# Where three pieces of work stand in a fused graph layer and expert layer: scatters, xhat tiles, first statistics

### Which function is being tuned?

```python
def _L0_gnn_ref(node_features, adj_matrix, W, b):
    degree = jnp.sum(adj_matrix, axis=-1)
    d_inv_sqrt = jnp.power(degree, -0.5)
    d_inv_sqrt = jnp.where(jnp.isinf(d_inv_sqrt), 0.0, d_inv_sqrt)
    norm_adj = adj_matrix * d_inv_sqrt[:, :, None] * d_inv_sqrt[:, None, :]
    transformed = jnp.einsum('bnf,of->bno', node_features, W) + b
    return jax.nn.relu(jnp.einsum('bnm,bmo->bno', norm_adj, transformed))

def _L0_ffn_ref(x, W1, b1, Wg, bg, Wd, bd):
    xf = x.reshape(-1, orig_shape[-1])
    H = jax.nn.gelu(xf @ W1 + b1, approximate=False)      # 128 -> 512
    probs = jax.nn.softmax((H @ Wg + bg) / TEMP, axis=-1)  # 8 experts
    assign = jnp.argmax(probs, axis=-1)
    out = jnp.zeros_like(xf)
    for e in range(Wd.shape[0]):
        y = H @ Wd[e] + bd[e]
        sel = (assign == e)[:, None]
        out = out + jnp.where(sel, probs[:, e:e + 1] * y, 0.0)
    return out.reshape(orig_shape)

x = x + _L0_gnn_ref(_layernorm(x, axis=-1), adj, L0_gnn_W, L0_gnn_b)
x = x + _L0_ffn_ref(_layernorm(x, axis=-1), L0_ffn_W1, ...)
```

### What does the change do?

`scattered_by` adds one scatter instead of two to the three of each of the iterations 30, 31 and 32, so that four tiles are scattered there in place of five; the three tiles left follow later, one in front of each store. `DVE_TILES` is 1 in place of 2: VectorE forms one xhat tile of a group and ScalarE three. The tile that is new to ScalarE stands ahead of `logits_copy`, and behind `adj_copy` as long as there is no group `three`. In the first iteration of VectorE, `x_statistics` of group 1 stands ahead of its `degrees` in place of behind.

```diff
-DVE_TILES = 2
+DVE_TILES = 1
...
 def scattered_by(c):
 
-    even = 3 * (min(c, JOIN - 1) - 3) + 2 * max(0, min(c, JOIN - 1) - (GROUPS - 3))
+    even = 3 * (min(c, JOIN - 1) - 3) + max(0, min(c, JOIN - 1) - (GROUPS - 3))
...
             def body(k, c):        # ScalarE
                 nxt, cur, one, two, three = (group(k, c + d) for d in (1, 0, -1, -2, -3))
+                if nxt and three:
+                    normalize1(nxt, 1)
                 if three:
                     logits_copy(three)
                 if nxt and not two:
                     adj_copy(nxt)
+                if nxt and not three:
+                    normalize1(nxt, 1)
...
             def normalize_tile(g, t):        # VectorE
+                if t >= DVE_TILES:
+                    return
...
                 list_early(c, 1)
+                if three_on and c == A_FIRST - 1:
+                    x_statistics(three_on)
                 if three_on:
                     degrees(three_on)
                 list_early(c, 2)
-                if three_on:
+                if three_on and c > A_FIRST - 1:
                     x_statistics(three_on)
```

### What does the profiler show before the change?

How to read it: one execution, slowest core, us unless ns; L and a number is a source line. 1 busy time by engine, 2 the same in 40 slices (tenths; PEclk the granted TensorE clock), 3 DMA queues, 4 the chain that set the end, 5 groups by cost and what they waited for, 6 DMA issues and landing times.

```text
span 493.5 us, 14633 instructions
## 1 busy us (share of the span) xinstructions
PE 478.3 (97%) x3400; PEld 399.2 (81%) x3401; DVE 420.6 (85%) x1953; ACT 342.3 (69%) x725; POOL 361.1 (73%) x408
## 2 busy tenths in 40 slices
PE   6899999999999999999989999999999999999995
PEld 6777877777777777787658999999999999999995
DVE  5999999999999999999958887777777777777773
ACT  2588988988998898898766555555555555555551
POOL 3535877887887878787877777787877865665666
PEclk9999999999999999999999999999999999999999
DMA  8449244244234234201244443333333322322111
GB/s 218 115 128 258 85 116 119 72 114 120 69 111 120 78 102 121 79 23 34 76 117 108 101 104 93 96 91 102 112 106 100 89 80 83 83 80 76 46 43 32
DMA packets 68808, 48.15 MB, mean 98 GB/s; under 512 B 8963, under 2 KB 64391, under 8 KB 68752
## 3 DMA queue, kind: packets, MB, share of 16 engines
q1 hardware_dynamic: 58832, 29.66, 24.4%
q0 software_dynamic: 8416, 17.52, 10.2%
q10 hardware_dynamic: 1504, 0.35, 0.4%
HBM read 29.35 MB, written 18.60 MB: 97 GB/s over the span
## 4 chain that ended last, share of the span: by engine, by line
PE 47%; POOL 35%; issue 13%; DVE 2%; DMA 1%; ACT 0%; SPq 0%; POOLq 0%; ACTq 0%; DVEq 0%
POOL table L464 18%; POOL pow_out L443 10%; PE ps_h L652 6%; PE ps_h L654 6%; PE ps_h L653 6%; PE ps_a L666 6%; PE ps_f L666 6%; PE ps_u L666 6%; PE ps_g L666 6%; POOL rows L448 6%; PE ps_x L641 3%; DMA adj_in<-in_adj_dram 1%; POOL rows L455 1%; POOL out_dram L494 1%; POOLq L289 0%
## 5 line engine op out<-in xcount | busy, mean ns | idle before, releaser
L494 POOL DMA_INDIRECT out_dram<-result,token x135 | 134.0, 993 | 38.6 <-issue 31.3
L826 ACT ACTIVATE hidden_q<-ps_h,b_col 128x512 f32<-128x512 f32 (+1 forms) x136 | 92.9, 683 | 87.0 <-PE ps_h L654 86.2
L464 POOL DMA_INDIRECT table<-rows,index x128 | 126.1, 985 | 35.0 <-issue 35.0
L779 ACT ACTIVATE hidden<-ps_h,b_col 128x512 f32<-128x512 f32 x128 | 84.9, 689 | 3.6 <-PE ps_h L567 3.6
L652 PE MATMUL ps_h<-yhat_hi,w_hi 128*128 128x512 f32 (+1 forms) x136 | 64.7, 475 | 0.3 <-ACT hidden_q L826 0.3
L565 PE MATMUL ps_h<-x2hat_hi,w_hi 128*128 128x512 f32 x128 | 59.4, 464 | 1.7 <-issue 0.8
L443 POOL TENSOR_TENSOR pow_out<-pow_in,minus_half 128x8 f32<-128x8 f32 x32 | 52.7, 1648 | 9.7 <-DVE pow_in L1026 9.7
L448 POOL TENSOR_TENSOR rows<-pow_in,minus_half 128x4 f32<-128x4 f32 x32 | 33.3, 1042 | 32.4 <-DVE pow_in L1026 32.4
L654 PE MATMUL ps_h<-yhat_hi,w_lo 128*128 128x512 f32 (+1 forms) x136 | 53.4, 393 | 0.0
L653 PE MATMUL ps_h<-yhat_lo,w_hi 128*128 128x512 f32 (+1 forms) x136 | 53.1, 391 | 0.0
L566 PE MATMUL ps_h<-x2hat_lo,w_hi 128*128 128x512 f32 x128 | 50.6, 395 | 0.0
(11 more groups left out here) (145 smaller groups left out, 1187.2 us busy)
## 6 DMA issues: line engine op xcount, KB each, us to landing
rows_b<-table SPq DMA_DIRECT2D x135, 69.5 KB
x_in<-in_x_dram SPq DMA_DIRECT2D x32, 256.0 KB, 3.3
adj_in<-in_adj_dram SPq DMA_DIRECT2D x32, 256.0 KB, 3.7
out_dram<-result,token POOLq DMA_INDIRECT x135, 2.3
wd_sb<-in_L_ffn_Wd_dram SPq DMA_DIRECT2D x4, 512.0 KB, 8.2
table<-rows,index POOLq DMA_INDIRECT x128, 2.9
table<-filler SPq DMA_DIRECT2D x9, 69.5 KB
bd_all<-in_L_ffn_bd_dram SPq DMA_DIRECT2D x1, 512.0 KB, 7.1
```

Source lines behind the costliest of these rows:

```text
L464: pool.indirect_dma_start(table, bass.IndirectOffsetOnAxis(ap=index[:, n % UR, t:t + 1], axis=0), rows[:, n % UR, t], None).then_inc(scatt ...
L494: pool.indirect_dma_start(out_rows, bass.IndirectOffsetOnAxis(ap=token[:, q.slot, t:t + 1], axis=0), result[:, q.slot, t], None, bounds_ch ...
L779: act.activation(hidden[:, c], ps_h[c % 2][:], ACT.Gelu, bias=b1_col[:, c:c + 1]).then_inc(h_sb, 1)
L826: act.activation(hidden_q[:, q.slot2, c, q.cols], ps_h[c % 2][:, q.cols], ACT.Gelu, bias=b1_col[:, c:c + 1]).then_inc(bh_sb, 1)
```

### How long did it take before?

| what | before |
|---|---|
| device time, median of 3 | 494.99 us |
| the profiled execution: its own time, its span | 495.37 us, 493.5 us |
| busy: TensorE, VectorE, ScalarE, GpSimd | 478.3, 420.6, 342.3, 361.1 us |
| busy in 100 to 150 us, of 50 us: TensorE, VectorE, ScalarE, GpSimd | 50.00, 49.39, 45.23, 40.13 us |
| xhat tile on VectorE (L952), on ScalarE (L741), mean of one | 338, 482 ns |
| one scatter (L464): mean, and idle time before most of them | 985 ns, 0.30 us |
| granted TensorE clock, mean of the span | 0.998 |

### What was predicted before the run?

It took TensorE and VectorE to run without a gap in the steady graph iterations, so no shorter period; 0.9 (join) + 0.4 (start) + 0.2 (slack) = 1.5 us less, so 493.5 us, range 492.5 to 494.8.

### Faster or slower?

The edit hardly moved the run time (+0.36%).

| | before | after |
|---|---|---|
| device time, median of 7 runs each | 495.47 us | 497.15 us |
| the profiled execution: its own time, its span | 495.37, 493.5 us | 496.87, 495.1 us |
| busy: TensorE, VectorE, ScalarE, GpSimd | 478.3, 420.6, 342.3, 361.1 us | 477.9, 415.8, 354.8, 364.8 us |

The ratio is 1.0036 with a 95% interval of 1.0024 to 1.0048: the change makes the kernel slower by about 1.7 us, where 1.5 us less was forecast. The kernel before is 495.47 us over these seven executions and 495.08 us over the fifteen beside the experiments; each comparison uses its own.

What follows compares the result with a forecast made beforehand.

Steps and rivals of the forecast that it cites:

- the steady graph iterations: Middle of graph stage: TensorE, never idle, keeps the 7.27 us period; one tile less on VectorE gives about 0.2 us overall.
- the start: First iterations: group 1's statistics (0.8 us) fill VectorE's 1.02 us adjacency wait, ScalarE's tiles give part back; 0.4 us won.
- ScalarE's third tile: Ahead of logits_t: a tile of 0.48 us, about 0.39 us not overlapped, just fits ScalarE's 0.44 us wait.
- the strongest way to slower: ScalarE's tile misses its gap, logits_t and TensorE come 0.1 us late in 29 iterations: 496.5 us; slower overall 0.07.
- the join: Where the graph pipeline drains: one scatter less in each of two iterations clears GpSimd's queue before pow_in comes; 0.9 us.
- the three scatters put off: Moved beside later stores, where GpSimd was said to have room; no time was counted for them.

### Why was the prediction wrong?

The main cause: the edit of the scatter count also decides where GpSimd's loop of stores begins, and by whole trips of six quads where it ends. It moved quads 29, 30 and 31 from the stores that are written out, each of which waits for its own tile's result, into the loop, whose stores wait for all four results of a quad. GpSimd then begins quad 31 at 479.3 us, after its fourth result; with the loop's place put back it begins at 475.5, after its first. From there 11 stores at about 1.3 us each follow with no further wait, so the kernel ends about as much later. By the traces quad 31 is the one that matters: with quads 29 and 30 in the loop GpSimd still idles 2.1 us ahead of quad 31. With only the place of the loop put back the changed kernel took 492.95 us, 2.1 us below the kernel before beside it (495.08); the kernel before with only the loop's place changed took 498.24 us, 3.2 us above it.

- The prediction said that TensorE sets the period of the steady graph iterations and that a tile less on VectorE gives 0.2 us over the stage. The period hardly moved, 7.26 us where it was 7.27. From group 0's logits_t (ScalarE's copy of the gate's product, one for each group) to that of group 28 the three traces with one tile on VectorE take 203.7 to 203.9 us and the three with two tiles 204.0 to 204.2 (203.97 at the least). So about 0.3 us is gained, but kernels with the same tiles differ among themselves by 0.2 us, and the three with one tile also have the statistics moved at the start; the size fits the forecast only within that spread.
- It said that ScalarE's third tile just fits into the 0.44 us in front of logits_t. Right: the wait is gone from the trace and the period did not grow. What the prediction named as the strongest way to slower, a tile that does not fit, did not happen: with the tiles and the statistics alone the kernel took 494.50 us against 495.08. The 496.5 us that it gave for this case (29 times 0.1 us on 493.5 is 496.4) stand near the measured 497.15 by coincidence.
- It counted 0.9 us for the join, because GpSimd's powers (-0.5) would no longer stand behind five scatters. Right: from the logits_t of group 28 to that of group 31 it takes 0.96 us less, and 0.97 us less with the number of scatters changed alone.
- It counted 0.4 us for the start. Group 0's logits_t comes 0.42 us earlier in the trace, but that this is the number forecast is in part luck: it stands at 33.43, 33.67 and 34.10 us in the three traces without this part of the change and at 32.81, 32.88 and 33.25 us in the three with it, 0.75 us apart in the mean. The landing of the first loads differs from run to run too (the first statistics start at 4.21 us before and 4.44 us after). The direction is shown, the size is not.
- The step that failed is the sentence that the three scatters put off go in beside later stores, where GpSimd has room. GpSimd has that room: its queue waits for results again by quad 21 (0.28 us, then mostly 1.6 us for each quad), and the tail, from the start of TensorE's last ps_u matmuls to the end, is 6.1 us when only the loop is put back, where it was 6.6 us before. But the prediction's sum had no term for the end of the kernel, and it grew by 3.0 us (9.6 us for 6.6). The sentence looked at the time that the scatters need and not at what else is computed from their number. `SCATTERING` is computed by `scattered_by`, which the diff changes, `first` and `trips` follow from it, and the two kinds of wait in `store` can be read in the listing. Working out the remainder before and after, (33 - 5) and (33 - 8) over six, where 33 is `QUADS - 1` and 5 and 8 are `first`, both four whole trips, shows that the written-out end shrinks from five quads to two.
- With that, the sum would have been 1.5 us won and about 3 us lost. The size of the loss also was in the trace of before: quad 31's first store began 1.66 us after GpSimd was free, with the first of four results, and a wait for the fourth adds the distance between those two results, 480.39 - 476.78 = 3.6 us, to a queue that pauses only once from there to the end (0.68 us in place of 0.30 ahead of quad 32's second store). With only the loop's place changed the kernel before lost 3.2 us.

The Trainium skill, page "Perfetto Trace Analysis", section "Summary: the profiler window per engine type", states that the profiler's window of a DMA issued by GpSimd covers the generation of its descriptors and not the movement of the data. The trace agrees as far as it goes: from 480 to 490 us in the kernel after GpSimd is busy for 7.85 us, 7.48 of them with stores, while the DMA engines are busy for 0.14 of the time. The tail is thus paced by GpSimd's own work, store after store, and what counts is when that queue can begin.

What stays open: with the loop put back, the tail is 0.5 us shorter than before (6.1 us for 6.6), and that is part of the 2.1 us won, beside 0.6 us that the tiles and statistics gained alone and 1.0 us in the join. Most of the 0.5 us lies ahead of quad 32's second store: there GpSimd stood idle for 0.68 us before and for 0.30 us, as between any two stores, with the loop put back. The profile puts the 0.68 us down to a result of VectorE, but the store started at 484.26 us and that tile's result had been there since 482.63, so the cause of this pause is not shown. With the tiles and the statistics changed alone it is there again (0.80 us).

### What carries over to other kernels?

A count that a diff changes may also place a loop's ends: work out the written-out remainder before and after, and what the two versions of the body wait for. Here a body that waits for a whole group delayed nothing that the traces show while GpSimd had slack (it idled about 1.6 us for each quad), but it cost nearly the whole distance from the group's first result to its last (3.2 us of 3.6) once nothing after it could absorb the wait. When a change has several parts, measure it with the loop's place held as well, or a real gain (2.1 us here) can be read as a loss.

### What did the runs show that was not expected?

- With three quads of 34 waiting for the whole quad in place of each tile, and nothing else changed, the kernel took 3.2 us more of 495, though GpSimd still idles 2.10 us just before the last of them. After that idle time come 11 stores of 0.98 to 1.10 us, with 0.30 us idle between two of a quad and no longer wait.
- The work moved to ScalarE fits a gap of 0.44 us though one tile is recorded with 0.50 us: it starts at 127.51 us, while the copy before it (from 127.02 us, 0.59 us long) is not over, and logits_t starts at 128.05 us, 0.54 us later, in the same period of 7.26 us.
